# A two-layer local-attention kernel: rows normed by GpSimd and shifted by DMA, tap products in another order, new instruction orders

### Which function is being tuned?

```python
x = x + conv(layernorm(x))        # long convolution over the sequence, by FFT in the reference, plus x*omega
h = layernorm(x)
for l in range(2):                # x below is h; the result is added to x
    q, k, v = split(shift_token(h) @ wqkv[l])   # shift_token: features 64..127 come from the token before
    q, k = rotary(l2norm(q) * qs), rotary(l2norm(k) * ks)
    h = h + local_attention(q, k, v) @ wo[l]    # 8 heads of 64, window 64 and the window before it
    u = layernorm(shift_token(h)) * lg + lb
    a, g = split(u @ w1[l] + b1[l])
    h = h + (a * gelu(g)) @ w2[l] + b2[l]
x = x + h
```

### What was edited?

The norm of rows moves from ScalarE to GpSimd. The rows' features 64 to 127 are written to SBUF shifted by one token with DMAs (`shift_in`), so that the transposed block is copied and subtracted whole and not in halves. The `taps` products take the two halves of the output in turn. All five instruction orders are new.

```diff
-        x = sb("x", [P, NBLK, D])[:, :, :].rearrange("p r (a d) -> p r a d", a=2)
+        x3 = sb("x3", [P, NBLK, 3, DH])
+        x = x3[:, :, 1::-1, :]
+        x_shifted = x3[:, :, 1:3, :].rearrange("p r a d -> p r (a d)")
...
-        hT = sb("hT", [P, 2, 1 + LEN], F32R)
+        hT = sb("hT", [P, 2, 2, P], F32R)
...
+            def shift_in(m):
+                l, r, b = place(m)
+                if l == 0:
+                    need(sp, ln_done[1], r + 1)
+                else:
+                    need(sp, mlp_added, r // CB + 1)
+                need(sp, ht_mm, m - BLKS + 1)
...
+                for lo, hi in RUNS:
+                    sp.dma_start(x3[lo:hi, r, 2, :], x3[lo - 1:hi - 1, r, 0, :]).then_inc(xs_in[b], 16)
+                if b:
+                    sp.dma_start(x3[0:1, r, 2, :], x3[P - 1:P, r - 1, 0, :]).then_inc(xs_in[b], 16)
...
             def taps(s):
...
-                for u in range(2):
-                    pe.wait_ge(spread_done, u + 1)
-                    for g in range(GROUPS):
+                for g in range(GROUPS):
+                    for u in range(2):
                         nc.tensor.matmul(p_t[u * HALFSPAN:(u + 1) * HALFSPAN, g * TAPS * CHANNELS:(g + 1) * TAPS * CHANNELS],
...
             def tin(m):
-                if l == 0:
-                    need(pe, ln_done[1], r + 1)
-                else:
-                    need(pe, mlp_added, r // CB + 1)
+                need(pe, xs_in[b], 16 * shift_parts(b) * (m // BLKS + 1))
                 small_free()
-                nc.tensor.transpose(p_in, x[:, r].rearrange("p a d -> p (a d)"), ident[:, :]).then_inc(ht_mm, 1)
+                nc.tensor.transpose(p_in, x_shifted[:, r, :], ident[:, :]).then_inc(ht_mm, 1)
...
             def hi(m):
                 need(act, ht_mm, m + 1)
...
-                nc.scalar.activation(kept(0, m), p_in[0:DH], ACT.Copy).then_inc(ht_hi, 1)
-                nc.scalar.activation(moved(0, m), p_in[DH:D], ACT.Copy).then_inc(ht_hi, 1)
+                nc.scalar.activation(hT[:, m % 2, 0, :], p_in, ACT.Copy).then_inc(ht_hi, 1)
...
             def lo(m):
-                need(dve, ht_hi, 2 * m + 2)
-                nc.vector.tensor_tensor(kept(1, m), p_in[0:DH], kept(0, m).bitcast(F32), ALU.subtract)
-                nc.vector.tensor_tensor(moved(1, m), p_in[DH:D], moved(0, m).bitcast(F32), ALU.subtract).then_inc(ht_copied, 1)
+                need(dve, ht_hi, m + 1)
+                nc.vector.tensor_tensor(hT[:, m % 2, 1, :], p_in, hT[:, m % 2, 0, :].bitcast(F32),
+                                        ALU.subtract).then_inc(ht_copied, 1)
...
+            def pair_norm(i, k):
...
+                    nc.gpsimd.tensor_scalar(x[:, r], halves(x1[:, r, :]), ln_nm[:, i, k, n:n + 1], ln_rs[:, i, k, n:n + 1],
+                                            ALU.add, ALU.mult).then_inc(ln_done[k], 1)
```

Of the orders, the parts that the prediction speaks of. SyncE's list at its end:

```diff
-mlp_in6 store4 shift_v14 store5 shift_v15 mlp_in7 store6 store7
+mlp_in6 store4 shift_v14 shift_v15 mlp_in7 store5 store6 store7
```

TensorE's list, from its start to `score0` (of the warmups only their number), and the number of warmups in all, 70 before and 68 after:

```diff
-13 warmups, fwda0 taps0, 2, tspec0, 3, tspec1 backa0, 10, tin0 fwdb0, 1, kproj0 qproj0 tbias0, 1, tin1 fwda1, 3, backb0 tk0 kproj1 qproj1 vproj0 tq0, 2, score0
+16 warmups, fwda0 taps0, 2, tspec0, 2, tspec1 backa0, 9, fwdb0 tin0, 3, kproj0 qproj0 tbias0, 1, tin1 fwda1, 3, backb0 kproj1 qproj1 tq0 vproj0 tk0, 1, score0
```

More of the change, by code:

```diff
@@ L57 @@
 SP_ORDER = """
-load_next1 shift_v0 shift_v1 shift_v2 mlp_in0 shift_v3 shift_v4 mlp_in1 shift_v5 shift_v6 mlp_in2 shift_v7 shift_v8
-mlp_in3 shift_v9 shift_v10 shift_v11 mlp_in4 shift_v12 mlp_in5 shift_v13 mlp_in6 store4 shift_v14 store5 shift_v15
-mlp_in7 store6 store7
+shift_in0 shift_in1 shift_in2 shift_v0 shift_in3 shift_v1 shift_in4 shift_v2 mlp_in0 shift_v3 load_next1 shift_in5
+shift_in6 shift_v4 mlp_in1 shift_v5 shift_in7 shift_v6 shift_in8 mlp_in2 shift_in9 shift_v7 shift_v8 shift_in10
@@ L61 @@
+shift_in11 mlp_in3 shift_v9 shift_in12 shift_v10 shift_in13 mlp_in4 shift_v11 shift_in14 shift_v12 mlp_in5 shift_in15
+shift_v13 mlp_in6 store4 shift_v14 shift_v15 mlp_in7 store5 store6 store7
 """
 PE_ORDER = """
-warmup0 warmup1 warmup2 warmup3 warmup4 warmup5 warmup6 warmup7 warmup8 warmup9 warmup10 warmup11 warmup12 fwda0 taps0
-warmup13 warmup14 tspec0 warmup15 warmup16 warmup17 tspec1 backa0 warmup18 warmup19 warmup20 warmup21 warmup22
-warmup23 warmup24 warmup25 warmup26 warmup27 tin0 fwdb0 warmup28 kproj0 qproj0 tbias0 warmup29 tin1 fwda1 warmup30
@@ L66 @@
[L66 to L80, removed]
@@ L81 @@
-warmup62 warmup63 warmup64 warmup65 warmup66 mt7 warmup67 warmup68 upc7 upa7 upb7 warmup69 down7
+warmup0 warmup1 warmup2 warmup3 warmup4 warmup5 warmup6 warmup7 warmup8 warmup9 warmup10 warmup11 warmup12 warmup13
+warmup14 warmup15 fwda0 taps0 warmup16 warmup17 tspec0 warmup18 warmup19 tspec1 backa0 warmup20 warmup21 warmup22
+warmup23 warmup24 warmup25 warmup26 warmup27 warmup28 fwdb0 tin0 warmup29 warmup30 warmup31 kproj0 qproj0 tbias0
+warmup32 tin1 fwda1 warmup33 warmup34 warmup35 backb0 kproj1 qproj1 tq0 vproj0 tk0 warmup36 score0 fwdb1 backa1 tpe0
@@ new lines @@
+tpo0 tin2 vale0 valo0 vproj1 tin3 tk1 kproj2 qproj2 tq1 warmup37 warmup38 score1 vproj2 backb1 tpo1 tpe1 warmup39
+valo1 vale1 warmup40 tout0 qproj3 tk2 kproj3 tout1 tq2 warmup41 score2 wout0 vproj3 wout1 tpo2 tpe2 tin4 valo2 vale2
+warmup42 tq3 kproj4 tk3 qproj4 score3 mt0 vproj4 warmup43 warmup44 tpo3 tin5 tpe3 upa0 valo3 vale3 upc0 upb0 kproj5
+tout2 qproj5 tq4 tk4 tout3 score4 wout2 vproj5 wout3 tpo4 tpe4 tin6 warmup45 valo4 vale4 tq5 vproj6 tk5 qproj6 score5
+kproj6 down0 warmup46 tpo5 tout4 mt1 tpe5 valo5 vale5 tin7 upc1 upb1 kproj7 upa1 qproj7 warmup47 wout4 tk6 tq6 tout5
@@ new lines @@
+score6 wout5 vproj7 tin8 tpo6 warmup48 tpe6 valo6 tk7 tq7 vale6 score7 tin9 kproj8 qproj8 mt2 vproj8 tpe7 down1 tout6
+upb2 tpo7 warmup49 vale7 valo7 upc2 upa2 qproj9 wout6 kproj9 tq8 tout7 tk8 tin10 warmup50 score8 down2 vproj9 tpe8
+wout7 tpo8 vale8 valo8 tq9 tin11 tk9 qproj10 score9 kproj10 vproj10 warmup51 warmup52 warmup53 mt3 tpe9 tpo9 tout8
+vale9 valo9 upa3 upb3 kproj11 qproj11 vproj11 tk10 wout8 tout9 tq10 upc3 score10 wout9 tin12 tpo10 warmup54 tpe10
+valo10 tk11 tq11 tin13 vale10 score11 kproj12 mt4 qproj12 vproj12 down3 tpo11 tpe11 tout10 valo11 vale11 upb4 qproj13
@@ new lines @@
+kproj13 tk12 upa4 wout10 upc4 tq12 tout11 score12 wout11 tin14 tpe12 vproj13 tpo12 vale12 tq13 tk13 valo12 score13
+qproj14 kproj14 down4 vproj14 tpo13 mt5 tpe13 warmup55 valo13 vale13 tin15 upa5 qproj15 kproj15 warmup56 tout12 upb5
+tk14 tout13 wout12 tq14 upc5 score14 wout13 tq15 vproj15 down5 tk15 tpe14 score15 tpo14 vale14 valo14 mt6 tpe15 tout14
+tpo15 vale15 valo15 warmup57 wout14 tout15 upb6 wout15 upa6 upc6 warmup58 warmup59 warmup60 down6 warmup61 warmup62
+warmup63 warmup64 warmup65 mt7 upc7 upb7 upa7 warmup66 warmup67 down7
@@ L82 @@
 """
 ACT_ORDER = """
[L84 to L93, removed]
@@ L94 @@
-ga6 gc6 mhi7 gc7 ga7 gb7
+gates0 ctaps0 ctaps1 negown0 wqkvhi0 negnext0 hi0 sqk0 sqq0 wonehi0 hi1 sqk1 cq0 sqq1 ck0 cv0 expe0 expo0 cpe0 cpo0
+hi2 ck1 sqk2 hi3 sqq2 cq1 cv1 expo1 expe1 cpo1 cpe1 cv2 cout0 sqq3 ck2 sqk3 cq2 cout1 expo2 expe2 cpo2 cpe2 hi4 cv3
+wonehi1 cq3 sqk4 ck3 sqq4 expo3 mhi0 expe3 cv4 cpo3 cpe3 hi5 ga0 gc0 gb0 sqk5 cout2 sqq5 cq4 ck4 cout3 expo4 expe4
+cpo4 cpe4 hi6 cv5 wqkvhi1 cq5 ck5 sqq6 cv6 expo5 sqk6 expe5 cpo5 mhi1 cpe5 cout4 hi7 gb1 gc1 sqk7 ga1 sqq7 ck6 cq6
+cout5 expo6 expe6 cpo6 cv7 cpe6 hi8 ck7 cq7 hi9 expe7 sqq8 mhi2 sqk8 cpe7 cv8 expo7 cout6 cpo7 gb2 gc2 ga2 sqq9 sqk9
@@ new lines @@
+cq8 ck8 cout7 hi10 expe8 expo8 cpe8 cpo8 cq9 ck9 sqq10 hi11 cv9 expo9 sqk10 expe9 cv10 mhi3 cpe9 cpo9 cout8 ga3 gb3
+sqk11 sqq11 cv11 ck10 cout9 cq10 gc3 expo10 expe10 cpo10 cpe10 hi12 ck11 cq11 hi13 sqk12 mhi4 expo11 sqq12 expe11 cv12
+cpo11 cpe11 gb4 cout10 sqq13 sqk13 ck12 ga4 gc4 cq12 cout11 expe12 expo12 cpe12 hi14 cpo12 cv13 cq13 ck13 sqq14 expo13
+sqk14 expe13 mhi5 cpo13 cpe13 cv14 hi15 ga5 sqq15 sqk15 cout12 gb5 ck14 cq14 gc5 cout13 expo14 cq15 expe14 ck15 cv15
+cpe14 cpo14 expe15 expo15 cpe15 cpo15 mhi6 cout14 cout15 ga6 gb6 gc6 mhi7 gc7 gb7 ga7
@@ L95 @@
 """
 DVE_ORDER = """
[L97 to L110, removed]
+params0 ystat0 factors0 init0 grow0 grow1 grow2 grow3 init1 grow4 scatter0 scatter1 grow5 own0 cmula0 cadda0 wqkvlo0
@@ new lines @@
+ystat1 nextspan0 init2 conva0 zstat0 cmulq0 tables0 wqkvlo1 cmulb0 lo0 ystat2 rotk0 rotq0 biases0 sumsq0 wqkvlo2
+clamp0 ystat3 lo1 cmula1 cadda1 cmulq1 convb0 zstat1 rotk1 sumsq1 maxo0 maxe0 clamp1 rotq1 cmulb1 conva1 lo2 recip0
+norm0 wonelo0 lo3 sumsq2 clamp2 maxo1 maxe1 rotq2 rotk2 zstat2 recip1 norm1 convb1 zstat3 rotq3 sumsq3 clamp3 maxo2
+maxe2 adda0 rotk3 adda1 lo4 recip2 norm2 mstat0 rotk4 maxo3 maxe3 sumsq4 clamp4 mlo0 rotq4 recip3 norm3 lo5 hida0
+hidb0 hidc0 rotk5 sumsq5 clamp5 maxo4 maxe4 adda2 rotq5 adda3 wonelo1 lo6 recip4 norm4 mstat1 maxo5 maxe5 rotq6 madd0
@@ new lines @@
+rotk6 sumsq6 mlo1 clamp6 recip5 norm5 lo7 hidb1 hidc1 rotk7 hida1 sumsq7 clamp7 adda4 rotq7 maxo6 maxe6 adda5 mstat2
```

(90 more changed lines are left out.)

### Where does the old version spend its time?

One profiled execution on the slowest core, in us unless ns is written; L12 is line 12 of the kernel. 1 busy time (PEld: TensorE's weight loads), 2 busy tenths in 40 slices (PEclk: granted clock), 3 DMA queues, 4 the chain that ended last, 5 costly groups with the idle time before them and its releaser, 6 DMA issues.

```text
span 241.4 us, 6762 instructions; the slowest of 8 cores (239.2 to 241.4 us)
## 1 busy us (share of the span) xinstructions
PE 230.1 (95%) x2342; PEld 178.2 (74%) x2342; DVE 167.3 (69%) x394; ACT 156.4 (65%) x363; POOL 161.4 (67%) x155
## 2 busy tenths in 40 slices
PE   8999999899999999999999999999998999959993
PEld 3687587687677687788678886887797877748752
DVE  3509999979886876788488959785885877423322
ACT  2114542787686889697788977796978786743520
POOL 4102679797989889999829955997698499530030
PEclk9999999999999999999999999999999999976999
DMA  4977003001202000130021002120000200140000
GB/s 109 244 216 231 18 3 130 21 5 39 54 3 56 3 22 3 25 79 3 11 47 26 0 15 47 44 47 18 19 5 11 48 0 3 44 102 0 15 22 23
DMA packets 10795, 10.91 MB, mean 45 GB/s; under 512 B 3933, under 2 KB 7946, under 8 KB 10762
## 3 DMA queue, kind: packets, MB, share of 16 engines
q1 hardware_dynamic: 10762, 10.48, 17.0%
HBM read 5.70 MB, written 0.52 MB: 26 GB/s over the span
## 4 chain that ended last, share of the span: by engine, by line
PE 91%; issue 3%; DMA 2%; DVE 2%; ACT 2%; SPq 0%; POOL 0%; DVEq 0%; ACTq 0%; POOLq 0%
PE p_s L431 15%; PE p_qk L384 9%; PE p_qk L607 8%; PE p_v L384 6%; PE p_small L635 6%; PE p_s L582 5%; PE p_t L384 5%; PE p_small L679 5%; PE p_v L626 3%; PE p_t L598 3%; PE p_t L550 3%; PE p_small L484 3%; PE p_v L467 3%; PE p_t L557 3%; PE p_t L591 3%
## 5 line engine op out<-in xcount | busy, mean ns | idle before, releaser
L1217 POOL TENSOR_TENSOR rn<-ss,minus_half 128x16 f32<-128x16 f32 x16 | 47.0, 2935 | 3.7 <-DVE ss L1039 2.6
L787 ACT ACTIVATE pS<-p_s,nmax 128x128 f32<-128x128 f32 x128 | 35.6, 388 | 6.9 <-DVE nmax L1043 6.9
L431 PE MATMUL p_s<-minus_half 128*16 128x256 f32 x140 | 37.7, 403 | 1.1 <-POOL minus_half L1137 0.9
L1200 POOL TENSOR_TENSOR qk<-t,rn 128x512 f32<-128x512 f32 x32 | 33.1, 1054 | 1.2 <-POOL rn L1217 0.7
L384 PE MATMUL p_qk<-wqkv,hT 128*128 128x512 f32 x96 | 27.0, 408 | 0.0
L1195 POOL TENSOR_TENSOR t<-t 128x512 f32<-128x512 f32 x16 | 20.4, 1275 | 7.2 <-DVE t L1013 7.2
L1221 POOL TENSOR_TENSOR mrs<-mrs,minus_half 128x2 f32<-128x2 f32 x8 | 5.6, 706 | 28.5 <-DVE mnm L1094 28.4
L431 PEld LDWEIGHTS p_s<-minus_half 128*16 128x16 f32 x140 | 11.8, 100 | 17.4 <-issue 5.5
L1190 POOL TENSOR_TENSOR t<-t 128x512 f32<-128x512 f32 x16 | 20.5, 1280 | 6.1 <-DVE t L1013 6.0
L1009 DVE TENSOR_TENSOR t<-p_qk,tab 128x512 f32<-128x512 f32 x32 | 21.9, 686 | 3.6 <-ACT sq L749 2.4
L1043 DVE TENSOR_REDUCE nmax<-p_s 128x4 f32<-128x512 f32 x32 | 20.8, 687 | 5.0 <-PE p_s L582 4.6
(11 more groups left out here) (121 smaller groups left out, 522.4 us busy)
## 6 DMA issues: line engine op xcount, KB each, us to landing
Vs<-V SPq DMA_DIRECT2D x28, 130.0 KB, 2.3
wqkv_in<-in_wqkv_dram SPq DMA_DIRECT2D x2, 768.0 KB, 6.7
w_in<-in_w_dram SPq DMA_DIRECT2D x2, 341.0 KB, 8.5
x<-in_x_dram SPq DMA_DIRECT2D x4, 128.0 KB, 11.8
wave<-in_wave_dram SPq DMA_DIRECT2D x1, 512.0 KB, 4.1
back<-in_back_dram SPq DMA_DIRECT2D x1, 512.0 KB, 5.4
tab<-in_rope_dram SPq DMA_DIRECT2D x1, 512.0 KB, 11.7
wo<-in_wo_dram SPq DMA_DIRECT2D x1, 512.0 KB, 10.7
```

The source lines that it names most:

```text
L431: nc.tensor.matmul(p_s[0:2 * HEADS, 512:512 + 2 * P], minus_half[:, :], minus_half[:, 0:1].broadcast_to([P, 2 * P]), start=True, stop=True)
L787: last = nc.scalar.activation(pS[:, m % 2, j, :], p_s[:, j * P:(j + 1) * P], ACT.Exp, bias=nmax[:, m % 2, j:j + 1])
L1200: return nc.gpsimd.tensor_tensor(qk[:, m % 2, cols].rearrange("p (h d) -> p h d", d=DH), t1[:, m % 2, cols].rearrange("p (h d) -> p h d", ...
L1217: nc.gpsimd.tensor_tensor(rn[:, m % 2, :], ss[:, m % 2, :], minus_half[:, :], ALU.pow).then_inc(rn_done, 1)
```

### How long did it take before?

| | before |
|---|---|
| median of 3 runs | 244.06 us (244.01 to 267.4) |
| the profiled execution's time, its span on the slowest core | 243.18 us, 241.4 us |
| spans of the eight cores | 239.2 to 241.4 us |
| TensorE (PE) busy | 230.1 us, 95% |
| VectorE (DVE), ScalarE (ACT), GpSimd (POOL) busy | 167.3, 156.4, 161.4 us |
| chain that ended last | PE 91%, issue 3%, DMA 2%, DVE 2%, ACT 2% |
| DMA from issue to landing, `Vs<-V` | 28 transfers, 130 KB, median 2.3 us |

### What happened to the run time?

New time over old: 1.0078, so slower.

| | before | after |
|---|---|---|
| median (9 runs each, one session) | 243.65 us | 245.43 us |
| ratio, 95% interval | | 1.0078, 1.0054 to 1.0101 |
| profiled execution's time, its span on the slowest core | 243.18, 241.4 us | 245.18, 243.4 us |
| spans of the eight cores | 239.2 to 241.4 us | 241.2 to 243.4 us |

The kernel is 0.8% slower; 240.8 us was predicted, with a range of 237 to 244.5. (Some executions on eight cores take some per cent longer at a lower clock on one die, whatever the kernel; the comparisons here leave those out.)

A forecast was written before the change was run, and what follows sets the result against it. The prediction took TensorE to bound the kernel, busy 230.1 of 241.4 us. Fillers -0.8, taps -1.5 and the hole near the end -1.0 summed to -3.3 us, so 240.8 us, with a range of 237 to 244.5 us.

The forecast's parts named there:

- The row shifts by DMA are hidden: Before each transpose: rows pass GpSimd and a DMA, about 0.45 us plus 2.3 us landing, taken as hidden behind TensorE work.
- the norm, put at 0.45 us: Rows' norm on GpSimd, ahead of the shift DMA and transpose: about 0.45 us added, taken as hidden.
- its strongest way to the other side: SyncE's in-order queue delays shifts of V; TensorE idles twice for 2 to 3 us, half clock after each; about 250 us.
- Time moves only with what TensorE executes: Whole kernel: time follows TensorE's work, fillers included, and its few holes; little with work taken from ScalarE and VectorE.
- by their fillers alone (-0.8 us): New order: 68 fillers in place of 70, three more ahead of the first forward transform; -0.8 us.
- The tap products gain 1.5 us: 64 tap matmuls, alternating output halves at the value products' rate, take 2.2 us instead of 3.64; -1.5 us.
- The hole near the end shrinks by a store moved out of the way, 1.0 us, at most 5: Block 14's wait for shifted V: a third of 2.6 us and some slow stretch; -1.0 us, up to -5 if clock holds.

### Why was the prediction wrong?

The forecast was 240.8 us, a gain of 3.3 us; measured were 245.43 us against 243.65, a loss of 1.8 us. The main cause of the loss is one of the new DMAs, the row shift of block 9. SyncE issues it in order behind a step that waited 11.2 us for something else, a packet of TensorE's instructions then falls into its flight, and TensorE stands idle ahead of the block's transpose, for 1.9 us on core 0. With that one issue moved ahead the kernel took 0.9987 times the kernel before (one execution) and not 1.0078, and the last MLP's output product came 2.2 us earlier on the mean of the eight cores. The other losses are smaller pieces: core 0 was 5.3 us behind at block 13's output product, 1.1 us of it by the first scores, 1.0 us from there to the scores of block 7, 1.9 us at block 9, and 1.2 us after it. A gain near the end (3.8 us on core 0, 2.5 us on the mean of the cores), which was forecast smaller and for another reason, hid about half of the loss or, on core 0, more.

- *The row shifts by DMA are hidden.* This step failed. The prediction counted the work of TensorE between a block's rows being ready and its transpose, and found plenty; it didn't ask when SyncE would reach the issue. For block 9 the ready rows waited over 11 us in SyncE's list. The shift's last piece then landed in 2.3 to 3.7 us on the eight cores, each with a 16 KB instruction packet in flight, and TensorE stood idle 0.5 to 1.95 us; issued 13 us earlier, with no packet in flight, the piece landed in 1.7 us and nothing waited. Which share of the idle time is the packet's wasn't tried. For block 0 TensorE waited 1.3 us: the norm, put at 0.45 us, took 1.52 us for that row. The prediction named the in-order queue as its strongest way to the other side, but for the shifts of V, with two waits and half clock after each, and 250 us; it was the row shift, once, with the half clock following on one core of eight.
- *Time moves only with what TensorE executes.* This step failed too. The prediction priced the new orders by their fillers alone (-0.8 us). From block 9's transpose to block 13's output product core 0's TensorE was busy 80.8 us before and 80.4 after, yet the stretch took 82.6 and 83.9 us: it stood idle 3.5 us and not 1.9, in waits of 0.5 us at most, none of them for shifted rows. GpSimd's norms of rows end before 84 us, ahead of this stretch. That leaves the new orders as the cause; none of the five was tried alone. With the shift DMAs taken out of the changed kernel and the half-row copies back, the first scores came 1.4 us earlier than in the kernel before, yet the stretch took 85.6 us and block 13's output product came 3.4 us late. That kernel took 246.92 us, as five of its cores also caught the packet told below (spans of 243.1 to 245.5 us); the other three took 240.9 to 241.6 us.
- *The tap products gain 1.5 us.* This step was right (its own rates give 3.64 less 2.2, so 1.4 us): they take 1.99 us instead of 3.64, and alone the new tap order takes the kernel before to 0.9956 times its time, 1.1 us less.
- *The hole near the end shrinks by a store moved out of the way, 1.0 us, at most 5.* Size and reason were off, and that it came out as a gain is luck. The stretch from block 13's output product to the last but one MLP took 22.8 us before and 19.0 after on core 0. But moving the stores alone left the transfer's landing at 4.28 us and the kernel at 0.998 times its time. What held the transfer up was a 16 KB packet of TensorE's own instructions in the middle of it. Over nine profiled kernels with eight cores each, the traces show the shift of V of block 14 landing in 3.55 to 4.46 us on 37 cores, all with such a packet during it, and in 2.34 to 2.50 us on the 35 others, none with one. All eight cores of the kernel before are of the first kind, all eight after of the second. Taking 71 fulfilled waits out of the kernel before moved the packet from 211.6 to 214.3 us and made the kernel 0.95% faster (240.38 us), with no work and no order changed.

The Trainium skill, "Runtime: NRT & Kernel Launch", section "Instruction fetch mechanics", says that a sequencer refills its instructions in 16 KiB blocks of 256 over a DMA queue of its own, at a cost that is "mostly hidden". The traces agree on the blocks: 20 packets and 0.33 MB on queue q8. They don't agree on the cost, for a kernel whose TensorE waits for a transfer at that moment: 1.2 to 2.1 us later landing, up to 1.8 us more wait (2.7 for 0.9 us on two cores of one run), and on some cores half clock behind it. The page "DMA: Bandwidth & Descriptors" of the Trainium skill, section "Queues, rings and completion order", says that a transfer is split across up to 16 engines and that each engine takes turns between its queues by whole packets. That is in line with one instruction packet, which took 0.9 to 1.8 us here, delaying the whole transfer.

What the half clock near the end costs by itself can be read from the cores of the kernel before. Core 5 had the late landing but kept its clock, and took 20.8 us from block 13's output product to the last but one MLP; core 0, with 6.8 us at half clock, took 22.8. Without the late landing core 0 takes 19.0 us in the changed kernel and 18.8 in the one with 71 waits fewer.

### What carries over to other kernels?

An issue list in order is a schedule of its own: for each new DMA, ask what stands ahead of it in the list and how long that waits, not only how much work covers its flight. When a change moves the time by a few us in a place that it hardly touches, look at the DMA queues there for instruction packets, and compare cores of one run that have them in the window with cores that don't, before a store or an order gets the credit. A small gain or loss that hangs on such a packet can come or go with a few instructions: 71 removed waits gained 0.95% here. With two fillers added, the changed kernel came to block 13's output product 1.3 us earlier than without them, then caught the packet on five cores and took 0.65% more. And an order of steps has a price that its fillers don't show: compare TensorE's idle time over the same steps, not its busy time alone.
